# Linear attention on one core: output additions inside the next tile's attention, and values projected ahead of the router difference

## The chip, the cores and the metric

The kernel runs on 1 core of one Trainium2 chip. The metric is the device time of one execution in microseconds (us). The engines of the core work side by side, each through its own list of instructions in order, and wait for each other on semaphores: TensorE (PE) does the matmuls and the transposes, VectorE (DVE) the elementwise work and the reductions, ScalarE (ACT) the activations and most copies out of PSUM, GpSimd (POOL) a few elementwise products, and SyncE (SP) issues the transfers.

## What is computed

The program is a stack of two layers; the change touches only the last stage, the linear attention at the end of the second layer. It takes x (512 positions, a batch of 4 that here plays the part of the sequence, 512 channels), and computes, cut to what matters:

```
x = silu(x_prev * conv_w[:, 0] + x * conv_w[:, 1])     # x_prev: one step back among the 4
q = silu(x @ Wq);  k = x @ Wk;  v = x @ Wv;  g = x @ Wg
q = rotary(q);  k = rotary(k)
logits = einsum('bhld,hdr->bhlr', v, router_w)         # 2 routes for each of 16 heads
scores = softmax(logits);  onehot = one_hot(argmax(scores), 2)
# q is weighed by its score and by 1 / (how often its route came so far), k by its route
qk = einsum('bhld,bhmd->bhlm', q_exp, k_exp) * HDK ** -0.5, lower triangle kept
o = qk @ v
o = (o - mean(o)) / sqrt(var(o) + eps)                 # for each head
out = x_in + (silu(g) * o) @ Wout
```

A sequence has only 4 steps, so the attention itself is elementwise work over 4 x 4 pairs. With two routes only the difference of the two logits is needed; it is a matmul with a 512 x 16 matrix made from Wv and router_w.

## The kernel before, in words

`linear_attention` cuts the 512 positions into 4 tiles (t = 0 to 3) of 128, one position on each partition. L is 4 (the steps), NC is 4 (blocks of 128 channels), JT is 4 (the tiles). The order of the work on each engine is written out by hand; nothing schedules it. What follows names the parts by their functions.

PE, `project(t, first, stop)`: 13 uses of a PSUM bank for a tile. Use 0 is the router difference ("d", L1937, 16 matmuls of 16 columns), then 4 for the values ("v", 512 columns, 4 matmuls each), 4 for queries and keys ("k"), 4 for the gates ("g"), all on L1942. They go round four banks, and a use waits until the bank's last content was copied out (f_pf). fp32 matmuls stand as two records each in the trace, so 16 of them are a row "x32". `output(t)` transposes the attention's result f_ot (L1952), waits for the copies of the transposes (f_te), and multiplies by Wout in 4 blocks m = 0 to 3 (L1960). These go into two banks in turn, so that block m has to wait until block m - 2 was added and its bank is free:

```
if t or m >= 2:
    pe.wait_ge(f_out, ZERO + t * NC + m - 1)
```

PE's list is: project(0), project(1), then for t = 2 and 3 the router, values and keys of t, output(t - 2), the gates of t; and at the end output(2), output(3).

DVE, `attend(t)`: sign and size of the router difference (L2115, L2116), the rotation (L2123 to L2128), counts (L2130 to L2136), the products of queries and keys (L2145, L2146) and their scaling (L2148 to L2151), `convolve(t + 2)` where there is such a tile (L2075 to L2087), then the weighed sums of the values into f_ot (L2162 to L2174), which may only overwrite f_ot once PE has transposed tile t - 1 (a wait on f_t). Then the normalization: sums (L2187, L2189), subtraction of the mean (L2191), sums of squares (L2196; the squares are ACT's, L2014), the reciprocal of the deviation (L2206), and two halves of the product with the gates (L2209), each after POOL's product of its half (L1915); these let PE transpose (f_o). `add(t, m)` (L2094) adds block m of output(t) to x, and so frees its bank; it counts up f_out. Before the change the additions of tile t - 1 stand at these places: blocks 0 and 1 at the end of attend(t), blocks 2 and 3 in attend(t + 1) between L2136 and L2145; in the last tile all four of tile 2 are spread inside attend(3).

ACT copies each use out of its bank (`evict`), computes the first sigmoid (`sigmoid`, L1979), the SiLU of the convolved input (`silu`, L1984), `score` (L2008), `squares` (L2014, L2016) and the copies of the transposes (`turned`, L2025), in a list written out by hand.

The first use waits also for f_w2: the 512 x 16 matrix of the router difference is made by DVE in `router` (L2101 to L2107), after convolve(0) and before convolve(1).

Of the kernel before, what the change touches and what calls it, by code (L numbers as in the profile page):

```python
# [21 lines left out]
ZERO = 1  # L22
# [1809 lines left out]
def linear_attention(nc, io, g):  # L1832
# [7 lines left out]

    USES = ["d"] + ["v"] * L + ["k"] * L + ["g"] * L
    ROUTER, VALUES, KEYS, GATES, END = 0, 1, 1 + L, 1 + 2 * L, 1 + 3 * L
    f_in, f_g, f_sig, f_r, f_cv, f_xs, f_own, f_o, f_std, f_sc, f_d, f_st, f_var, f_out = (
# [6 lines left out]
    with ExitStack() as st:  # L1850
# [28 lines left out]
        with nc.Block() as block:  # L1879
# [39 lines left out]
            def _(pe):  # L1919
                def project(t, first, stop):  # L1920
                    if first == 0:
                        pe.wait_ge(f_xs, ZERO + t + 1)
                    x = xs[t % 2]
                    for use in range(first, stop):
                        i = t * END + use
                        if t == 0 and use in (ROUTER, VALUES, KEYS, GATES):
                            if use == ROUTER:
                                pe.wait_ge(f_w2, ZERO + L + 2)
                            else:
                                pe.wait_ge(f_wt[use // L], ZERO + 16)  # L1930
                        if i >= 4:
                            pe.wait_ge(f_pf, ZERO + i - 3)
                        ps = ps_p[i % 4]
                        if USES[use] == "d":
                            for l in range(L):
                                for c in range(NC):
                                    mm = pe.matmul(ps[:, l * HEADS:(l + 1) * HEADS], x[:, l * NC + c, :], w2[:, c, :],  # L1937
                                                   start=c == 0, stop=c == NC - 1)
                        else:
                            w, l = {"v": wv, "k": wqk, "g": wg}[USES[use]], (use - 1) % L  # L1940
                            for c in range(NC):
                                mm = pe.matmul(ps[:], x[:, l * NC + c, :], w[:, c, :], start=c == 0, stop=c == NC - 1)  # L1942
                        mm.then_inc(f_p, 1)
# [19 lines left out]

                project(0, ROUTER, END)
                project(1, ROUTER, END)
                pe.wait_ge(f_wt[3], ZERO + 16)
                for t in range(2, JT):
                    project(t, ROUTER, GATES)
                    output(t - 2)
# [5 lines left out]
            def _(act):  # L1975
# [10 lines left out]
                def evict(t, first, stop):  # L1986
                    for use in range(first, stop):
                        i = t * END + use
                        act.wait_ge(f_p, ZERO + i + 1)
                        if use == ROUTER and t >= 3:  # L1990
                            act.wait_ge(f_o, ZERO + (t - 2) * 2)
                        if use == GATES and t >= 2:
                            act.wait_ge(f_o, ZERO + (t - 1) * 2)
                        ps, l = ps_p[i % 4], (use - 1) % L
                        if USES[use] == "d":
# [34 lines left out]
                sigmoid(1)  # L2030
                evict(0, ROUTER, VALUES)
                silu(1)
                evict(0, VALUES, GATES)
                score(0)
                evict(0, GATES, END)
                sigmoid(2)
                evict(1, ROUTER, KEYS)
                silu(2)
# [3 lines left out]
                score(1)  # L2042
                evict(2, ROUTER, KEYS)
                sigmoid(3)
# [5 lines left out]
                score(2)  # L2050
                evict(3, ROUTER, GATES)
                turned(1)
# [8 lines left out]
            def _(dve):  # L2061
# [48 lines left out]
                def attend(t):  # L2110
                    V, QK = v[t % 3], qk[t % 3]
                    last = t == JT - 1

                    dve.wait_ge(f_pf, ZERO + t * END + VALUES)
                    own(dve.tensor_scalar(K["sel"], dd[t % 3][:], 0.0, None, ALU.is_gt))  # L2115
# [21 lines left out]

                    if t >= 2:
                        add(t - 2, 2)
                        add(t - 2, 3)  # L2140
                    for l in range(L):
# [32 lines left out]
                    do(dve.tensor_tensor(o[:, 3, :], vw[:, 0, :], vw[:, 1, :], ALU.add))  # L2174
                    if last:
                        add(t - 1, 0)
# [9 lines left out]
                    for half in range(2):  # L2186
                        own(dve.tensor_reduce(K["mu"][:, some[half]], part(o, half), AX.X, ALU.add))  # L2187
                    own.sync()
                    do(dve.tensor_scalar(K["mu"], K["mu"], 1.0 / HV, None, ALU.mult))  # L2189
                    for half in range(2):  # L2190
                        dve.tensor_tensor(part(o, half), part(o, half), wide(K["mu"], half), ALU.subtract).then_inc(f_d, 1)  # L2191
                    if last:
                        add(t - 1, 1)
                    for half in range(2):
# [4 lines left out]
                        else:  # L2199
                            own(ins)  # L2200
                    if last:
                        add(t - 1, 2)
                    if last:
                        add(t - 1, 3)
                    dve.wait_ge(f_std, ZERO + t + 1)
                    do(dve.reciprocal(K["rs"], K["std_"]))  # L2206
                    for half in range(2):
                        dve.wait_ge(f_gp, ZERO + t * 2 + half + 1)
                        dve.tensor_tensor(part(o, half), part(gate[t % 2], half), wide(K["rs"], half), ALU.mult  # L2209
                                          ).then_inc(f_o, 1)  # L2210
                    if t and not last:
                        add(t - 1, 0)
                        add(t - 1, 1)

# [75 lines left out]
```

## Time and profile before

| | |
|---|---|
| time, median of 3 runs | 2462.71 us (2458.48 to 2463.92) |
| the profiled execution: its own time | 2463.2 us |
| its span in the trace | 2461.6 us |
| the stage that is changed | from 2138.7 us to the end, some 323 us |

The profile is one execution. Its times run from the start of its span. A row of the trace names the line, the operation, what is written and what is read; the bracket behind it says how long the engine had nothing to do before and which instruction ended that.

### The profile page before, as it was taken

Reading aid. Unit: us, or ns where it says so; the run is one execution under the profiler, and the core shown is the slowest. Engines: PE = TensorE matmul, PEld = TensorE weight load, DVE = VectorE, ACT = ScalarE, POOL = GpSimd, SP = SyncE. Lnnn points to the kernel's source line nnn. Section 1 sums busy time; section 2 is a strip of 40 time slices with the busy share of each in tenths; the row PEclk is TensorE's granted clock in tenths of the full one; section 3 lists DMA queues with packets and bytes.
Section 4 is the critical chain, followed back from the end, with each engine's and each line's share of the span. In section 5 each row is a group of like instructions: output and inputs, shape, how many; then the busy total and the mean of one; then the engine's idle time right before and its main releaser. Section 6 shows DMA issues by size and latency. Waiting matters only on the chain. (4 is left out here: it accounts for less than half of the span.)

```text
span 2461.6 us, 34193 instructions
## 1 busy us (share of the span) xinstructions
PE 2098.5 (85%) x11722; PEld 1178.2 (48%) x11723; DVE 1633.8 (66%) x2169; ACT 1065.0 (43%) x2036; POOL 599.3 (24%) x411
## 2 busy tenths in 40 slices
PE   0579998986799978989989999967989989599777
PEld 0245554543363435545545555643645656354333
DVE  8699999993133116878878882126657869747755
ACT  1266666663120003434434442214868879533221
POOL 0000000000111721010010000056667889600000
PEclk9989999996899999999999999987889989889889
DMA  2513040311200536264263232166111112310001
GB/s 98 201 44 138 26 138 27 121 31 39 106 1 5 205 120 210 94 220 161 94 216 128 96 98 72 60 208 175 31 36 36 45 39 58 102 50 16 17 0 51
DMA packets 115049, 222.38 MB, mean 90 GB/s; under 512 B 11760, under 2 KB 28656, under 8 KB 114928
## 3 DMA queue, kind: packets, MB, share of 16 engines
q1 hardware_dynamic: 95216, 152.58, 18.7%
q0 software_dynamic: 19712, 68.17, 8.0%
q8 instruction: 78, 1.28, 0.2%
q14 instruction: 43, 0.35, 0.0%
HBM read 140.89 MB, written 79.82 MB: 90 GB/s over the span
## 5 line engine op out<-in xcount | busy, mean ns | idle before, releaser
L1793 DVE TENSOR_TENSOR_SCAN v_h<-v_dA,bank 128x512 f32<-128x512 f32 x256 | 293.6, 1203 | 100.0 <-PE bank L1580 73.3
L1484 POOL TENSOR_TENSOR v_hC<-v_h,v_c 128x1024 f32<-128x1024 f32 x128 | 300.3, 2368 | 87.1 <-DVE v_h L1793 66.5
L1200 PE MATMUL bank<-wg,xgT 128*128 x640 | 211.9, 475 | 28.4 <-DMA wd<-in_WdT 28.4
L1221 PE MATMUL bank<-wd,hT 128*128 (+1 forms) x480 | 221.3, 596 | 9.2 <-DVE hT L1295 9.2
L1206 PE MATMUL bank<-wu,xgT 128*128 x640 | 202.9, 460 | 0.0
L1200 PEld LDWEIGHTS bank<-wg,xgT 128*128 128x128 f32 x640 | 125.0, 196 | 123.1 <-issue 74.9
L1711 ACT ACTIVATE v_dA<-v_delta,v_A 128x512 f32<-128x512 f32 x256 | 163.4, 711 | 0.7
L655 ACT ACTIVATE prob<-bank,nmax 128x128 f32<-128x128 f32 (+3 forms) x256 | 131.5, 530 | 41.8 <-DVE nmax L731 41.8
L1257 ACT ACTIVATE xgT<-bank 128x512 f32<-128x512 f32 x80 | 47.8, 597 | 233.2 <-PE bank L1193 233.2
L169 POOL TENSOR_TENSOR wka_p<-wka_eu,wka_f 128x512 f32<-128x512 f32 x28 | 36.8, 1316 | 436.3 <-ACT wka_eu L164 436.3
L1206 PEld LDWEIGHTS bank<-wu,xgT 128*128 128x128 f32 x640 | 115.7, 191 | 51.4 <-issue 0.7
L491 PE MATMUL bank<-at_r,at_wq 128*128 128x512 f32 x128 | 62.9, 636 | 78.8 <-DMA at_wq<-in_Wq 78.8
L1221 PEld LDWEIGHTS bank<-wd,hT 128*128 128x128 f32 (+1 forms) x480 | 85.1, 190 | 90.3 <-issue 90.0
L542 PE MATMUL bank<-ident,prob 128*128 128x128 f32 x640 | 97.5, 294 | 34.4 <-ACT prob L655 32.9
L665 ACT ACTIVATE probT<-bank 128x512 f32<-128x512 f32 (+1 forms) x176 | 90.1, 559 | 77.0 <-PE bank L542 40.9
L1578 PE MATMUL bank<-ident,v_sc 128*128 128x128 f32 x512 | 110.2, 299 | 13.1 <-ACT v_bd L1701 9.6
L731 DVE TENSOR_REDUCE nmax<-bank 128x1 f32<-128x128 f32 (+3 forms) x256 | 106.2, 477 | 10.5 <-PE bank L524 10.3
L542 PEld LDWEIGHTS bank<-ident,prob 128*128 128x128 f32 x640 | 78.8, 151 | 70.7 <-ACT prob L655 48.8
L918 PE MATMUL bank<-m_R,sg 128*128 128x512 f32 (+3 forms) x192 | 89.5, 610 | 26.0 <-DMA sd<-in_SdT 23.8
L1578 PEld LDWEIGHTS bank<-ident,v_sc 128*128 128x128 f32 x512 | 61.7, 148 | 100.9 <-DVE v_h L1793 54.5
L216 DVE RECIPROCAL wkb_back<-wkb_df 128x256 f32<-128x256 f32 x64 | 107.7, 1724 | 1.1
L1168 POOL DMA_DIRECT2D wg<-in_WgT x16 | 12.4, 775 | 368.0 <-PE bank L1221 270.4
(343 smaller groups left out, 4201.6 us busy)
## 6 DMA issues: line engine op xcount, KB each, us to landing
Xe_scratch<-zeros SPq DMA_DIRECT2D x16, 1280.0 KB, 11.6
xg<-Xe_scratch SPq DMA_DIRECT2D x80, 256.0 KB, 2.8
Ye_scratch<-ys SPq DMA_DIRECT2D x80, 256.0 KB, 2.0
v_c<-C_scratch SPq DMA_DIRECT2D x64, 256.0 KB, 3.2
wg<-in_WgT POOLq DMA_DIRECT2D x16, 704.0 KB, 5.7
wu<-in_WuT POOLq DMA_DIRECT2D x16, 704.0 KB, 7.1
wkb_f<-in_f SPq DMA_DIRECT2D x32, 256.0 KB, 2.8
wd<-in_WdT POOLq DMA_DIRECT2D x16, 512.0 KB, 7.7
```

What stands on the lines that cost most here:

```text
L216: own(dve.reciprocal(db[:, half], w["df"][:, half]))
L542: mm = pe.transpose(ps_t[q % 2][:, at:at + P], prob[hh][:, kb * P:kb * P + P], ident[:])
L655: act.activation(prob[hh][:, 0:n], ps_s[hh][:, 0:n], ACT.Exp, bias=nmax[:, hh:hh + 1], accum_out=rsum[grp % 2][:, qt, hh:hh + 1]).then_inc ...
L665: act.activation(probT[w % RING][:, 0:n], ps_t[q % 2][:, 0:n], ACT.Copy).then_inc(a_te, 1)
L731: dve.tensor_reduce(nmax[:, heads], banks[:, heads, 0:n], AX.X, ALU.max, negate=True).then_inc(a_nm, 1)
L1200: mm = pe.matmul(ps_g[p][:, 0:I], xgT[p][:, c, :], wg[:, bass.ds(par * GW + c * I, I)], start=c == 0, stop=c == NC - 1)
L1206: mm = pe.matmul(ps_u[p][:, 0:I], xgT[p][:, c, :], wu[:, bass.ds(par * GW + c * I, I)], start=c == 0, stop=c == NC - 1)
L1221: mm = pe.matmul(ps_y[:], hT[p][0:w, j, :], wd[0:w, bass.ds(par * DW + j * C, C)], start=j == 0, stop=j == len(IJ) - 1)
L1484: pool.tensor_tensor(hC[m % 2][:, two, :], h[m % 2][:, two, :], ring[m % RING][:].rearrange("p (o t) -> p o t", o=1).to_broadcast([P, 2, T ...
L1578: pe.transpose(there, scaled[m % 2][:, tt, c * P:c * P + P], ident[:])
L1711: act.activation(dA[m % 2][:, c, :], delta[b % 2][:, c, :], ACT.Exp, scale=A[:, c, n:n + 1]).then_inc(v_da, 1)
L1793: dve.tensor_tensor_scan(h[m % 2][:, c, :], dA[m % 2][:, c, :], ps_d[k % FILLS][:], 0.0, ALU.mult, ALU.add).then_inc(v_h, 1)
```

## The change

Two things are done. The four additions of tile t - 1 now stand inside attend(t) for each t from 1 on: block 0 after the weighed sums, block 1 after the sums of the mean, block 2 after the subtraction, block 3 after the sums of squares. And the four value projections of a tile come ahead of the router difference, on PE and in ACT's list of copies alike.

```
-    USES = ["d"] + ["v"] * L + ["k"] * L + ["g"] * L
-    ROUTER, VALUES, KEYS, GATES, END = 0, 1, 1 + L, 1 + 2 * L, 1 + 3 * L
+    USES = ["v"] * L + ["d"] + ["k"] * L + ["g"] * L
+    VALUES, ROUTER, KEYS, GATES, END = 0, L, 1 + L, 1 + 2 * L, 1 + 3 * L
+    ROW = [*range(L), 0, *range(L), *range(L)]
...
-                project(0, ROUTER, END)
-                project(1, ROUTER, END)
+                project(0, VALUES, END)
+                project(1, VALUES, END)
...
-                    project(t, ROUTER, GATES)
+                    project(t, VALUES, GATES)
...
-                evict(0, ROUTER, VALUES)
+                evict(0, VALUES, KEYS)
                 silu(1)
-                evict(0, VALUES, GATES)
+                evict(0, KEYS, GATES)
...
 def attend(t):
-                    dve.wait_ge(f_pf, ZERO + t * END + VALUES)
+                    dve.wait_ge(f_pf, ZERO + t * END + KEYS)
...
-                    if t >= 2:
-                        add(t - 2, 2)
-                        add(t - 2, 3)
...
                     do(dve.tensor_tensor(o[:, 3, :], vw[:, 0, :], vw[:, 1, :], ALU.add))
-                    if last:
+                    if t:
                         add(t - 1, 0)
...
                         own(dve.tensor_reduce(K["mu"][:, some[half]], part(o, half), AX.X, ALU.add))
+                    if t:
+                        add(t - 1, 1)
...
                         dve.tensor_tensor(part(o, half), part(o, half), wide(K["mu"], half), ALU.subtract).then_inc(f_d, 1)
-                    if last:
-                        add(t - 1, 1)
+                    if t:
+                        add(t - 1, 2)
...
-                    if last:
-                        add(t - 1, 2)
-                    if last:
+                    if t:
                         add(t - 1, 3)
...
-                    if t and not last:
-                        add(t - 1, 0)
-                        add(t - 1, 1)
```

The first place is DVE in attend(1), from the last two weighed sums to the start of attend(2). f_ot is the attention's result, f_mu, f_var_ and f_rs are the sums of the normalization, f_xo is the output with x added. Before:

```order
L2173 TENSOR_TENSOR f_vw<-f_vw 128x1024
L2174 TENSOR_TENSOR f_ot<-f_vw 128x512
L2187 TENSOR_REDUCE f_mu<-f_ot 128x32 x2
L2189 TENSOR_SCALAR f_mu<-f_mu 128x64
L2191 TENSOR_TENSOR f_ot<-f_ot,f_mu 128x1024 x2
L2196 TENSOR_REDUCE f_var_<-f_vw 128x32 x2
L2206 RECIPROCAL f_rs<-f_std_ 128x64
L2209 TENSOR_TENSOR f_ot<-f_gate,f_rs 128x1024 x2
L2094 TENSOR_TENSOR f_xo<-X,bank 128x4x128 x2
L2115 TENSOR_SCALAR f_sel<-f_dd 128x64
```

And with the change, from the last weighed sum:

```order
L2171 TENSOR_TENSOR f_ot<-f_vw 128x512
L2095 TENSOR_TENSOR f_xo<-X,bank 128x4x128
L2184 TENSOR_REDUCE f_mu<-f_ot 128x32 x2
L2095 TENSOR_TENSOR f_xo<-X,bank 128x4x128
L2188 TENSOR_SCALAR f_mu<-f_mu 128x64
L2190 TENSOR_TENSOR f_ot<-f_ot,f_mu 128x1024 x2
L2095 TENSOR_TENSOR f_xo<-X,bank 128x4x128
L2195 TENSOR_REDUCE f_var_<-f_vw 128x32 x2
L2095 TENSOR_TENSOR f_xo<-X,bank 128x4x128
L2203 RECIPROCAL f_rs<-f_std_ 128x64
L2206 TENSOR_TENSOR f_ot<-f_gate,f_rs 128x1024 x2
```

The line numbers shift by a few. The first addition moved from behind the product with the gates to ahead of the sums of the mean, and blocks 2 and 3, which stood in the next tile, are here too.

The second place is PE at the start of the stage, tile 0 and the first use of tile 1 (f_w2t is the router's matrix, f_wv, f_wqk and f_wg the weights, f_xst the convolved input). Before:

```order
L1937 MATMUL bank<-f_w2t,f_xst 128x16 x16
L1942 MATMUL bank<-f_wv,f_xst 128x512 x16
L1942 MATMUL bank<-f_wqk,f_xst 128x512 x16
L1942 MATMUL bank<-f_wg,f_xst 128x512 x16
L1937 MATMUL bank<-f_w2t,f_xst 128x16 x16
```

With the change:

```order
L1943 MATMUL bank<-f_wv,f_xst 128x512 x16
L1938 MATMUL bank<-f_w2t,f_xst 128x16 x16
L1943 MATMUL bank<-f_wqk,f_xst 128x512 x16
L1943 MATMUL bank<-f_wg,f_xst 128x512 x16
L1943 MATMUL bank<-f_wv,f_xst 128x512 x16
```

The values now stand ahead of the router's small matmuls, in all four tiles.

## Rows read from the trace of the kernel before

**Rows 1.** Waits from 2138 to 2462 us: total, times, longest.

```profile
PE bank L1960 <- DVE f_xo L2094: 32.6, 4, 14.7
PE bank L1937 <- DVE f_w2t L2107: 23.4, 1, 23.4
...
DVE f_ot L2162 <- PE bank L1952: 38.5, 3, 30.6
...
DVE f_rs L2206 <- ACT f_std_ L2016: 1.3, 3, 0.4
```

**Rows 2.** Timeline of PE: start, duration, what [idle before, what ended it].

```profile
2156.82 6.98 PE L1937 MATMUL bank<-f_w2t,f_xst 128*128 128x16 f32 x32 [23.44 <-DVE f_w2t L2107]
...
2206.75 3.64 PE L1937 MATMUL bank<-f_w2t,f_xst 128*128 128x16 f32 x32
...
2251.52 3.64 PE L1937 MATMUL bank<-f_w2t,f_xst 128*128 128x16 f32 x32
...
2287.65 7.11 PE L1960 MATMUL bank<-f_oT,f_wo 128*128 128x512 f32 x16 [0.83 <-ACT f_oT L2025]
2309.42 9.44 PE L1960 MATMUL bank<-f_oT,f_wo 128*128 128x512 f32 x16 [14.67 <-DVE f_xo L2094]
...
2388.67 9.08 PE L1960 MATMUL bank<-f_oT,f_wo 128*128 128x512 f32 x16 [14.75 <-DVE f_xo L2094]
...
2441.45 13.97 PE L1960 MATMUL bank<-f_oT,f_wo 128*128 128x512 f32 x32 [0.79 <-ACT f_oT L2025]
```

**Rows 3.** Timelines of ACT and DVE (one row each) at the stage's start.

```profile
2151.44 1.91 ACT L1984 ACTIVATE f_xst<-f_xst 128x2048 f32<-128x2048 f32 x1 [8.19 <-DVE f_xst L2087]
...
2152.05 2.29 DVE L2104 TENSOR_TENSOR f_vw<-f_wv,f_oT 128x2048 f32<-128x2048 f32 x1
```

**Rows 4.** Timeline of DVE, tiles 1, 2 and 3.

```profile
2286.92 0.69 DVE L2162 TENSOR_TENSOR f_ot<-f_v,f_dots 128x512 f32<-128x512 f32 x1 [6.90 <-PE bank L1952]
...
2297.07 2.35 DVE L2187 TENSOR_REDUCE f_mu<-f_ot 128x32 f32<-128x1024 f32 x2
...
2302.03 2.36 DVE L2196 TENSOR_REDUCE f_var_<-f_vw 128x32 f32<-128x1024 f32 x2
...
2308.69 1.27 DVE L2094 TENSOR_TENSOR f_xo<-X,bank 128x512 f32<-128x512 f32 x2
2309.89 0.18 DVE L2115 TENSOR_SCALAR f_sel<-f_dd 128x64 f32<-128x64 f32 x1
...
2319.43 1.22 DVE L2094 TENSOR_TENSOR f_xo<-X,bank 128x512 f32<-128x512 f32 x2
...
2334.91 0.23 DVE L2150 SCALAR_TENSOR_TENSOR f_fl<-f_sc_,f_rc 128x64 f32<-128x64 f32 x1 [7.08 <-ACT f_sc_ L2008]
2335.17 0.42 DVE L2151 TENSOR_TENSOR f_dots<-f_dots,f_fl 128x256 f32<-128x256 f32 x1
...
2366.17 0.69 DVE L2162 TENSOR_TENSOR f_ot<-f_v,f_dots 128x512 f32<-128x512 f32 x1 [30.57 <-PE bank L1952]
...
2415.51 0.69 DVE L2162 TENSOR_TENSOR f_ot<-f_v,f_dots 128x512 f32<-128x512 f32 x1 [1.04 <-PE bank L1952]
...
2435.62 0.69 DVE L2094 TENSOR_TENSOR f_xo<-X,bank 128x512 f32<-128x512 f32 x1 [0.94 <-PE bank L1960]
...
2436.80 2.36 DVE L2209 TENSOR_TENSOR f_ot<-f_gate,f_rs 128x1024 f32<-128x1024 f32 x2
```

**Rows 5.** Timeline of POOL, tile 1.

```profile
2301.05 5.50 POOL L1915 TENSOR_TENSOR f_gate<-f_ot,f_gate 128x1024 f32<-128x1024 f32 x2 [63.46 <-DVE f_ot L2191]
```

**Rows 6.** Windows, PE alone: stretch, length, busy, granted clock, DMA.

```profile
2156.80:2163.60 6.80, 6.79 (x32) 0.50 0.53 130
...
2255.00:2259.50 4.50, 4.50 (x9) 0.62 0.00 0
...
2416.20:2420.00 3.80, 3.80 (x5) 0.55 0.00 0
...
2424.90:2441.40 16.50, 9.62 (x33) 1.00 0.22 64
```

More of the change, by code:

```diff
@@ L1939, in project @@
                         else:
-                            w, l = {"v": wv, "k": wqk, "g": wg}[USES[use]], (use - 1) % L
+                            w, l = {"v": wv, "k": wqk, "g": wg}[USES[use]], ROW[use]
                             for c in range(NC):
@@ L1989, in evict @@
                         act.wait_ge(f_p, ZERO + i + 1)
-                        if use == ROUTER and t >= 3:
+                        if use == VALUES and t >= 3:
                             act.wait_ge(f_o, ZERO + (t - 2) * 2)
@@ L1993, in evict @@
                             act.wait_ge(f_o, ZERO + (t - 1) * 2)
-                        ps, l = ps_p[i % 4], (use - 1) % L
+                        ps, l = ps_p[i % 4], ROW[use]
                         if USES[use] == "d":
@@ L2036, in _ @@
                 sigmoid(2)
-                evict(1, ROUTER, KEYS)
+                evict(1, VALUES, KEYS)
                 silu(2)
@@ L2042, in _ @@
                 score(1)
-                evict(2, ROUTER, KEYS)
+                evict(2, VALUES, KEYS)
                 sigmoid(3)
@@ L2050, in _ @@
                 score(2)
-                evict(3, ROUTER, GATES)
+                evict(3, VALUES, GATES)
                 turned(1)
@@ L2111, in attend @@
                     V, QK = v[t % 3], qk[t % 3]
-                    last = t == JT - 1
-                    dve.wait_ge(f_pf, ZERO + t * END + VALUES)
+                    dve.wait_ge(f_pf, ZERO + t * END + KEYS)
                     own(dve.tensor_scalar(K["sel"], dd[t % 3][:], 0.0, None, ALU.is_gt))
```

## Prediction

> **What bounds the kernel now.** I read the waits of the last stage first, then the timelines of PE and DVE side by side, then the granted clock. The changed stage has no loop that would hide where time goes, so each idle stretch can be followed to what ended it. The waits [rows 1] name two places where PE stands still: for f_xo, the additions, 32.6 us in four waits, the longest 14.7, and for f_w2t, the router's matrix, 23.4 us once. DVE waits too, 38.5 us, for the transposes. Who sets the end changes from stretch to stretch. From 2156.8 to 2294.8 PE works almost without a gap [rows 2], so whatever moves its start moves all of that. In output(0) it stops 14.67 us because block 2 needs the bank of block 0, and the addition that frees it stands behind DVE's whole normalization: the weighed sums end at 2297.07, the addition starts at 2308.69 [rows 4]. DVE then waits 7.08 us for a score and 30.57 us for PE's transposes before the weighed sums of tile 2 at 2366.17 [rows 4], so PE's lost time is the path there. The same stop, 14.75 us, comes in output(1). After that DVE and PE are nearly level: DVE waits 7 us for the score behind the gates, and at 2415.51 only 1.04 us for the transposes. From 2415.5 on DVE's chain sets the end, up to the first product with the gates at 2436.80, and then output(3), 13.97 us of PE at the full clock.
>
> **The start.** PE's first use can now run as soon as the first SiLU is through: 2151.44 + 1.91 = 2153.35 against 2156.82 [rows 2, 3]. The weights Wv are there, since DVE's product reads them at 2152.05 without a wait. The router's matrix is ready when PE starts now, at 2156.8, long before four value projections are done (13.7 us; one use or block takes 13.97 / 4, 3.43 us and some start-up). That is 3.4 us. The second part is the clock. Project(0) takes 2206.75 - 2156.82 = 49.93 us, project(1), with the same matmuls, 2251.52 - 2206.75 = 44.77 [rows 2]; tile 0 pays 5.16 us because all of the router's small matmuls pass at a granted clock of 0.50, the 1.2 GHz level [rows 6], and the clock rises only in the values behind them. Where 512-column matmuls come first after an idle time, two blocks take 9.44 and 9.08 us instead of 7.11 [rows 2]: 2.33 and 1.97 us lost, 2.15 in the mean. So 5.16 - 2.15 = 3.0 us more are saved, if the small matmuls that now come fourth don't pull the clock down: 6.4 us together. Bounds: 3.4 with nothing of the clock, 6.4.
> The Trainium skill ("TensorE: Matmul & The Clock Gate", What's actually happening) says that the slow level is the default and that activity releases it. [...]
> What else the new order touches is covered: ACT's sigmoid(1), as large as the SiLU of 1.91 us, is over before the first values are done; silu(1) now comes behind the router's copy, at 2153.4 + 13.7 + 2.2 + 3.5 = 2173 and so is over before 2177, and PE wants it when project(0) is over, 2200. DVE's attend(0) needs all of values, difference and keys in either order.
>
> **Tile 1, output(0).** Times here are those of the old trace, before the 6.4 us are taken off. add(0, 0) can start at 2297.07. PE started 2309.42 - 2308.69 = 0.73 us after the addition's start, so now at 2297.80: 11.62 us earlier, the gap falls from 14.67 to 3.0 us. Block 3 needs add(0, 1), which comes 0.61 (one addition, half of 1.22 [rows 4]) and 2.35 us (sums of the mean) later and ends at 2300.7; block 2 ends at 2297.8 + 3.4 = 2301.2, so no wait. With the gap short the clock has no reason to be at 0.50 for these blocks, which is another 2.33 us. Sum 13.95. Block 3 ends at 2304.7. DVE's sums of squares, 2.36 us from 2302.03 on [rows 4], are pushed back by three additions, 1.8 us, so that it reaches add(0, 3) at 2306.2 and doesn't wait.
> On DVE, the two additions ahead of the subtraction push POOL's two products back by 1.2 us, and so the second product with the gates. The other two stand in time in which DVE waited: 0.44 us for f_std [rows 1], and until POOL's 5.50 us [rows 5] are over. So attend(2) starts where it did, 2309.9, and has lost the 1.22 us of add(0, 2) and add(0, 3) at 2319.43. DVE has 37 us to spare before tile 2's weighed sums, so PE alone decides there: they start at 2366.17 - 13.95 = 2352.2.
>
> **Tile 2 to tile 3.** Here DVE becomes the path. From the weighed sums of a tile to the next attend: 2309.89 - 2286.92 = 22.97 us, the same with four additions as with two (above). From there to the score: 2334.91 - 7.08 - 2309.89 = 17.94, less 1.22 for the additions gone: 16.7. Then 0.7 us of scaling (0.23 and 0.42 us, and what lies between them). Sum 40.4 us. The old distance is 2415.51 - 2366.17 = 49.34, so 8.9 us more are saved. PE would be ready sooner. Its blocks 2 and 3 start 10.15 + 0.73 us behind the weighed sums' start at 2352.2, as in tile 1, so they are over at 2370.0 and the gates at 2383.7; before, the gates ended at 2388.67 + 9.08 + 13.7 = 2411.5 and DVE had its transposes 4 us later, so now at 2387.8, against DVE at 2392.6. The 4.8 us between them are where the rest of the second 14.75 us goes: it is hidden behind DVE, and clock losses in output(1) cost nothing.
>
> **The end.** From weighed sums to the first product with the gates in tile 3: 2436.80 - 2415.51 = 21.3 us before, which held 0.94 us of waiting for the last block [rows 4]. Block 3 was late because add(2, 1), which frees its bank, stood behind the subtraction; it now stands ahead of it, and add(2, 3) finds its block done: 0.7 us saved. But PE is now idle some 4 us ahead of the last transposes (blocks 2 and 3 of output(2) are done 10.9 + 6.9 us behind the weighed sums' start, the first product with the gates 20.6 + 1.2), and output(3) may start at the slow level. Two rows bound this: a stretch of transposes with pauses was followed by a clock of 0.55, and 16.5 us of which only 9.62 were busy went by at 1.00 [rows 6]. So 0 to 2.3 us; I take 2.0, as 4 us of idle are longer than any pause in that second stretch.
>
> **Sum.** 6.4 + 13.95 + 8.9 + 0.7 - 2.0 = 27.95 us. The profiled execution took 2463.2 us (its span in the table above: 2461.6), and 2463.2 - 27.95 = 2435.3. The median of the runs shown is 0.5 us below it: 2434.8.
>
> **What isn't priced by a row.** Whether PE's clock falls in a pause of 3 us, and whether it falls in the router's matmuls. After those of tile 2 it was 0.62 for 4.5 us [rows 6], a loss of 4.5 x 0.38 = 1.7 us in the values behind them; after those of tiles 1 and 3 it wasn't. I leave one such loss in, as it was. It could be none (-1.7) or, with tile 0's now at the full clock too, and the pause in output(0), up to four or five (+6.8).
>
> **Rivals.**
> (1) The clock takes back a part. Each of the new short pauses and each of the router's groups is followed by a slow stretch of 1.7 to 2.3 us. For it: the fall at 2255 [rows 6] without any pause. Against it: two of three groups passed without one. Four more losses: 2434.8 + 7 = about 2442. Chance 0.14.
> The Trainium skill (same page, A second HAM failure mode: psum-queue depth-cycling) describes just that: short idles between groups of matmuls, as banks are handed round, make the clock go up and down. By that rule the two outputs with their pauses of 3 us would be slow again, and the result nearer to 2442.
> (2) The start gives nothing, as something else holds project(0) or its follower: only the 11.62 + 2.33 + 8.9 + 0.7 - 2 = 21.5 us are left, 2441. Speaks against it: PE had no gap in 130 us behind its start. Chance 0.05.
> (3) The early additions don't free PE. If block 3 or the gates wait on DVE anyway, the lost 14.7 us only move, and what is left is the start, 2456. Against it: DVE idles 37 us in tile 2. Chance 0.03.
> (4) Slower: the router's matmuls between values and keys hold the clock at 0.50 in each tile. All matmuls behind them would take twice their time; the four tiles' keys and gates are some 110 us at the full clock. It decides from the point where more than 28 us of loss come together, 56 us at the slow level; a quarter more, 35 us of loss, would give 2470. Against it: the clock returned within 4.5 us each time. Chance 0.02.
> The forecast has the rest, 0.76, with a range of its own of 2431 to 2439.
>
> **Numbers.** A measurement of this kernel tells no more than about 0.2%, 5 us, from no change. The forecast and rivals 1 and 2, and almost all of 3, are faster by more than that: 0.96. Same 0.02, slower 0.02. The range for 8 in 10: from 2430.5 (no loss of the clock at all, 2463 - 30 - 1.7 would be 2431) to 2441.5, which takes in half of rivals 1 and 2.
>
> **What the changed profile would show.** PE's first matmul at about 2153.4, on the values, the clock at 1.00 within some 5 us of it, project(1) starting near 2200.3. Waits of PE for f_xo of about 3 us in output(0) and output(1), and some 8 us in output(2), where DVE is late. Weighed sums of tile 2 near 2346, of tile 3 near 2386, the latter released by DVE's own chain and not by the transposes. The last matmuls some 28 us earlier. The prediction is wrong if DVE waits inside the normalization for add(t - 1, 3), if PE still stands over 10 us between blocks 1 and 2 of tiles 0 and 1, or if the granted clock is low in more than three stretches of the stage.

## The result

The changed kernel takes 2442.88 us in the median of five runs (2436.97 to 2448.56), against 2462.71 us before. The ratio is 0.992, with a 95% interval of 0.9903 to 0.9937: 19.8 us faster, where 27.9 us were forecast, and 1.4 us beyond the upper end of the range. The two stops of PE shrank as forecast; TensorE's clock took a part of the gain back.

Two lines of the page of the changed kernel. Its span is 23.2 us shorter than before, while PE, with the same 11722 matmuls, is busy 2.6 us longer (2098.5 us before).

```profile
span 2438.4 us, 34195 instructions
...
PE 2101.1 (86%) x11722; PEld 1176.3 (48%) x11723; DVE 1632.8 (67%) x2169; ACT 1064.7 (44%) x2036; POOL 599.9 (25%) x411
```

Not all of these 23.2 us are the change's. The stage opens with ACT's table load for the first sigmoid. Its row in the trace of the kernel before:

```profile
2138.75 1.28 ACT L1979 ACT_TABLE_LOAD   x1 [18.79 <-PEq L96]
```

and in that of the changed one:

```profile
2135.99 1.28 ACT L1980 ACT_TABLE_LOAD   x1 [18.77 <-PEq L96]
```

So 2.76 us had already come together in stages that are the same code. That is the spread between executions: in the fourteen profiles below this instruction starts between 2134.72 and 2141.82 us. The stage itself, from this instruction to the end of the span, is 2461.6 - 2138.75 = 322.85 us before and 2438.4 - 2135.99 = 302.41 us after: 20.4 us, in agreement with the medians. Below, this length of the stage is used to compare profiles, and medians to compare kernels. A stage length is that of one execution, a median that of five to eight, and the kernel before has one profile only.

The timeline of PE in the changed kernel (start, duration, what, idle before), the rows that answer to [rows 2], and two behind the router's matmuls:

```profile
2150.19 15.95 PE L1943 MATMUL bank<-f_wv,f_xst 128*128 128x512 f32 x32 [19.56 <-ACT f_xst L1985]
2165.98 3.64 PE L1938 MATMUL bank<-f_w2t,f_xst 128*128 128x16 f32 x32
...
2197.02 13.90 PE L1943 MATMUL bank<-f_wv,f_xst 128*128 128x512 f32 x32
...
2259.01 15.68 PE L1943 MATMUL bank<-f_wqk,f_xst 128*128 128x512 f32 x32
...
2277.91 7.11 PE L1961 MATMUL bank<-f_oT,f_wo 128*128 128x512 f32 x16 [0.83 <-ACT f_oT L2026]
2288.08 10.11 PE L1961 MATMUL bank<-f_oT,f_wo 128*128 128x512 f32 x16 [3.06 <-DVE f_xo L2095]
...
2325.49 4.34 PE L1938 MATMUL bank<-f_w2t,f_xst 128*128 128x16 f32 x32
2329.67 16.65 PE L1943 MATMUL bank<-f_wqk,f_xst 128*128 128x512 f32 x32
...
2359.73 10.12 PE L1961 MATMUL bank<-f_oT,f_wo 128*128 128x512 f32 x16 [3.13 <-DVE f_xo L2095]
...
2401.75 9.59 PE L1961 MATMUL bank<-f_oT,f_wo 128*128 128x512 f32 x16 [6.38 <-DVE f_xo L2095]
...
2418.18 13.97 PE L1961 MATMUL bank<-f_oT,f_wo 128*128 128x512 f32 x32 [0.73 <-ACT f_oT L2026]
```

The two stops of 14.7 us are pauses of 3.06 and 3.13 us now, as forecast. But the two blocks behind each take 10.1 us where 7.1 is the full speed, and even where the long stop stood ahead of them they took only 9.44 and 9.08 [rows 2]. And in tile 3 the router's small matmuls and the keys behind them take 4.34 and 16.65 us instead of 3.64 and 13.98. The granted clock of such stretches (windows of PE alone: stretch, length, busy, granted clock, DMA):

```profile
2285.00:2288.00 3.00, 0.02 (x1) 0.88 0.00 0
2288.00:2294.40 6.40, 6.32 (x8) 0.52 0.01 3
2325.50:2329.70 4.20, 4.20 (x34) 0.82 0.00 0
2329.70:2334.80 5.10, 5.10 (x7) 0.50 0.00 0
```

The clock falls to 0.50, the 1.2 GHz level, still within the pause, and stays there for the first six microseconds of the blocks behind it. Beside the router it falls although PE is busy throughout (4.20 of 4.20 us).

DVE in the changed kernel, rows that answer to [rows 4]:

```profile
2277.19 0.69 DVE L2159 TENSOR_TENSOR f_ot<-f_v,f_dots 128x512 f32<-128x512 f32 x1 [9.06 <-PE bank L1953]
...
2287.34 0.69 DVE L2095 TENSOR_TENSOR f_xo<-X,bank 128x512 f32<-128x512 f32 x1
...
2294.79 0.69 DVE L2095 TENSOR_TENSOR f_xo<-X,bank 128x512 f32<-128x512 f32 x1 [1.41 <-PE bank L1961]
...
2298.22 0.69 DVE L2095 TENSOR_TENSOR f_xo<-X,bank 128x512 f32<-128x512 f32 x1 [0.49 <-PE bank L1961]
...
2348.85 0.69 DVE L2159 TENSOR_TENSOR f_ot<-f_v,f_dots 128x512 f32<-128x512 f32 x1 [29.68 <-PE bank L1953]
...
2366.45 0.69 DVE L2095 TENSOR_TENSOR f_xo<-X,bank 128x512 f32<-128x512 f32 x1 [1.43 <-PE bank L1961]
...
2390.86 0.69 DVE L2159 TENSOR_TENSOR f_ot<-f_v,f_dots 128x512 f32<-128x512 f32 x1
...
2412.57 2.36 DVE L2206 TENSOR_TENSOR f_ot<-f_gate,f_rs 128x1024 f32<-128x1024 f32 x2
```

The addition of block 0 stands 10.15 us behind the start of the weighed sums, as forecast. DVE has to wait 1.4 us at the third addition and 0.5 at the fourth, because blocks 2 and 3 come slowly; and the weighed sums of tile 3 have no wait ahead of them: DVE's own chain decides there, as forecast.

### The profile page after: what moved, and what is told of

Read it like the earlier page. It is cut to its first block and busy times, and to the rows that moved or that the text cites. A ratio compares the mean times of both kernels' runs of the same rounds, so it can differ in the third digit from the quotient of the medians.

```text
span 2438.4 us, 34195 instructions
## 1 busy us (share of the span) xinstructions
PE 2101.1 (86%) x11722; PEld 1176.3 (48%) x11723; DVE 1632.8 (67%) x2169; ACT 1064.7 (44%) x2036; POOL 599.9 (25%) x411
## 6 DMA issues: line engine op xcount, KB each, us to landing
Xe_scratch<-zeros SPq DMA_DIRECT2D x16, 1280.0 KB, 11.8
```

## The experiments

Two theories stood against each other for the missing 7.5 us. **The clock**: the gain is lost in stretches at the slow level behind the short pauses and beside the router's matmuls. **The waits**: it is lost because DVE now stands inside the normalization for PE's blocks, whatever the clock. The table has the lost microseconds of PE at each place (duration less that at the full clock: 13.98 behind the router, 7.1 for two blocks, 17.3 for the router and the keys together) and the length of the stage in the profile of each kernel (the columns of the outputs are the two blocks behind the pause); then the median of its timed runs, with the ratio to the kernel before, timed together with it. The kernel before had medians of 2460.5 to 2462.7 us in these groups, so medians of different groups are compared by what each gained.

| kernel | router, tile 2 | output(0) | router, tile 3 | output(1) | output(2) | stage us | median us | ratio, 95% |
|---|---|---|---|---|---|---|---|---|
| before | 1.7 | 2.3 | 0 | 2.0 | two separate blocks | 322.85 | 2462.71 | |
| changed | 1.7 | 3.0 | 3.4 | 3.0 | 2.5 | 302.41 | 2442.88 | 0.992 (0.9903 to 0.9937) |
| changed, again | 1.7 | 3.0 | 3.4 | 3.0 | 2.5 | 302.87 | 2441.33 | 0.9912 (0.9893 to 0.993) |
| changed, third | 0 | 1.7 | 3.4 | 2.9 | 2.4 | 299.51 | 2443.60 | 0.9921 (0.9896 to 0.9947) |
| additions only | 0 | 1.7 | 3.4 | 2.9 | 2.5 | 306.26 | 2444.25 | 0.9919 (0.9901 to 0.9937) |
| values first only | 1.7 | 2.4 | 0 | 2.0 | two separate blocks | 316.31 | 2452.84 | 0.9964 (0.9952 to 0.9977) |
| unread matmuls in the pauses | 1.7 | 0 | 0 | 0 | 0 | 295.48 | 2431.77 | 0.9876 (0.9858 to 0.9893) |
| gates in the pauses | 1.7 | 0 | 0 | 0 | 3.0 | 291.94 | 2428.21 | 0.9868 (0.985 to 0.9886) |
| router spread | 0 | 1.7 | 0 | 0 | 1.4 | 292.68 | 2429.56 | 0.9874 (0.9855 to 0.9892) |
| gates in the pauses and router spread | 0 | 0 | 0 | 0 | 2.1 | 288.34 | 2426.77 | 0.9862 (0.9843 to 0.988) |
| the same, all pauses filled | 0 | 0 | 0 | 0 | 0 | 287.73 | 2423.65 | 0.9844 (0.9825 to 0.9862) |
| later by one matmul | 1.7 | 0 | 0 | 1.7 | 2.4 | 295.56 | (2435.20, one run) | |
| later by one, again | 1.7 | 0 | 0 | 1.7 | 2.5 | 295.45 | 2432.59 | 0.9878 (0.9856 to 0.99) |
| later by two matmuls | 1.7 | 1.7 | 0 | 0 | 3.1 | 298.55 | (2436.93, one run) | |

Some losses have no column. At the start each kernel with the values first loses some 2 us, and the two with the router first 5.2 and 5.4. Blocks 0 and 1 of output(2), ahead of its pause, lose 1.7 us in the kernel before, with the values first only, with unread matmuls in the pauses, with the gates there, and with two matmuls more; with both edits they lose 2.5, with all pauses filled 2.7. The last transposes lose up to 1.2 us.

**The additions alone.** The change with the old order of the projections:

```
-    USES = ["v"] * L + ["d"] + ["k"] * L + ["g"] * L
+    USES = ["d"] + ["v"] * L + ["k"] * L + ["g"] * L
```

> The additions are moved as in the change; the router difference stays ahead of the values. Theory of the clock (the missing part of the gain went to TensorE's slow level behind the short pauses): PE's pause between blocks 1 and 2 of output(0) is again 3 us, and the two blocks behind it take 9.4 to 10.1 us instead of 7.1; the kernel is 12 to 15 us faster than before. Theory of the waits (DVE now stands inside the normalization for PE's blocks, whatever the clock): the same pause, but 7.1 us for the blocks, and DVE still waits over 1 us at the third addition; gain of similar size. By the prediction on record it would be 21.5 us faster.

Measured: 16.7 us faster than before in the median, 16.6 in the stage; the clock theory had said 12 to 15, the prediction 21.5. The clock's losses are there with the old order too:

```profile
2294.11 8.83 PE L1961 MATMUL bank<-f_oT,f_wo 128*128 128x512 f32 x16 [3.06 <-DVE f_xo L2095]
...
2316.51 4.41 PE L1938 MATMUL bank<-f_w2t,f_xst 128*128 128x16 f32 x32
2320.77 16.57 PE L1943 MATMUL bank<-f_wv,f_xst 128*128 128x512 f32 x32
```

The third addition of tile 1 doesn't wait at all here, and yet 5.1 us are missing between the weighed sums of tile 1 and those of tile 2 (70.39 us where 65.30 were forecast): the 1.7 of output(0) and the 3.4 beside the router. It isn't the additions' waits that set them.

**The order alone.** The kernel before, with the values ahead of the router difference on PE and in ACT's list.

> Only the order of the projections is changed; the additions stand as before. Both theories: PE starts 3.4 us earlier in the stage and project(0) takes some 3 us less, so 6 to 7 us faster than before, with the two stops of 14.7 us untouched. If the gain is under 3 us, then something behind project(0) holds what it gives.

Measured: 8.2 us in the median (interval 5.7 to 11.8), 6.5 in the stage. The start is worth what was forecast, and the long stops stay 14.67 and 14.74 us:

```profile
2150.50 16.10 PE L1943 MATMUL bank<-f_wv,f_xst 128*128 128x512 f32 x32 [19.78 <-ACT f_xst L1985]
...
2300.16 9.50 PE L1961 MATMUL bank<-f_oT,f_wo 128*128 128x512 f32 x16 [14.67 <-DVE f_xo L2095]
```

The two parts together are 16.6 + 6.5 = 23.1 us of the stage, and the change as a whole 20.0 to 23.3 in its three profiles: they add up, within what the clock does.

**Unread matmuls in the pauses.** Extra work in the time in which PE stood:

```
+    if m == 2 and t < JT - 1:
+        for c in range(8 if t == JT - 2 else 4):
+            pe.matmul(ps_t[0][:], wo[:, c % NC, 0:P], oT[:, c % NC, :], start=True, stop=True)
     if t or m >= 2:
         pe.wait_ge(f_out, ZERO + t * NC + m - 1)
```

> The changed kernel, with matmuls that nobody reads put into the pauses between blocks 1 and 2: four of 512 columns in output(0) and output(1), eight in output(2). They are extra work of 3.4 and 6.9 us in time in which PE had nothing to do. Theory of the clock: the granted clock stays at 1.00 there, the two blocks behind take 7.1 us instead of 10.1, DVE's waits of 1.4 us at the third addition are gone, and the kernel is 3 to 6 us faster than the changed one (3.0 in output(0), 1.6 on DVE's path in tile 2, up to 1 in tile 3, less the 0.4 us by which four matmuls are longer than the pause). Theory of the waits: no gain, or 1 to 2 us slower, as the added matmuls delay block 2.

Measured: 29.2 us faster than before, and a stage of 295.48 us, 6.9 us shorter than that of the changed kernel's first profile: somewhat more than the 3 to 6 expected. (By the medians, each against the kernel before, it is 29.2 against 19.8, 9.4 us.) PE does 4 x 3.43 = 13.7 us of work more and the kernel is faster. Its windows in output(0), and beside the router of tile 3:

```profile
2283.80:2287.20 3.40, 3.40 (x9) 1.00 0.00 0
2287.20:2294.10 6.90, 6.90 (x18) 1.00 0.01 2
2321.50:2325.00 3.50, 3.50 (x33) 1.00 0.00 0
2325.00:2338.80 13.80, 13.80 (x34) 1.00 0.00 0
```

The clock stays at 1.00, the blocks take 7.03 us, and DVE's third addition finds its block done:

```profile
2292.21 0.68 DVE L2098 TENSOR_TENSOR f_xo<-X,bank 128x512 f32<-128x512 f32 x1
```

This speaks for the clock: the order of the additions is unchanged, and the waits went away with the slow stretches. But the pause itself is gone here too; the kernel with one matmul more, below, parts the two. It didn't come free at the end: output(3) took 16.39 us here instead of 13.97.

**Useful work in the pauses.** The first gate projection of the tile in place of the unread matmuls:

```
-    output(t - 2)
-    project(t, GATES, END)
+    output(t - 2, lambda: project(t, GATES, GATES + 1))     # called ahead of block 2
+    project(t, GATES + 1, END)
```

> The changed kernel, with the first gate projection of tile t, useful work of 3.4 us, moved from behind output(t - 2) into the pause between its blocks 1 and 2. Theory of the clock: as with the useless matmuls the clock stays at 1.00, and in output(0) the 3 us of pause are now filled with work that PE has to do anyway, so PE gains 3 us of pause and 3 us of clock before tile 2's weighed sums, and the kernel is 5 to 8 us faster than the changed one. Theory of the waits: only the pause is gained, 2 to 3 us.

Measured: a stage of 291.94 us, 10.5 us shorter than that of the changed kernel, and 32.8 us faster than before in the median, where the changed kernel had gained 19.8: 13.0 us more. More than the 5 to 8 expected: the 3.4 us beside the router in tile 3 are gone too, which neither theory had put there. Its PE rows, and DVE's weighed sums of tiles 2 and 3:

```profile
2287.01 3.60 PE L1943 MATMUL bank<-f_wg,f_xst 128*128 128x512 f32 x8
2290.44 7.03 PE L1963 MATMUL bank<-f_oT,f_wo 128*128 128x512 f32 x16
```

```profile
2341.34 0.69 DVE L2161 TENSOR_TENSOR f_ot<-f_v,f_dots 128x512 f32<-128x512 f32 x1 [21.66 <-PE bank L1953]
...
2381.72 0.69 DVE L2161 TENSOR_TENSOR f_ot<-f_v,f_dots 128x512 f32<-128x512 f32 x1
```

The distance between the two is 40.38 us. The prediction had 40.4 for DVE's chain without waits; the changed kernel needed 42.01.

**The router spread.** The 16 small matmuls in groups of four behind the second, third and fourth values and in their old place:

```
+    if VALUES < use < ROUTER:
+        small(t, use - 1)
```

> The changed kernel, with the 16 small matmuls of the router difference no longer together: four each stand behind the second, third and fourth values and in their old place. The same work, and the pauses in the outputs stay. If the falls of the clock beside the router's matmuls come from these standing together, the losses of 1.7 us in tile 2 and 3.4 us in tile 3 are gone: 5 us faster than the changed kernel, with the blocks behind the pauses still at about 10 us. If the falls beside the router in tile 3 only follow the pause in output(0), at most the 1.7 us of tile 2 are gained.

Measured: no loss beside the router in tiles 2 and 3, a stage of 292.68 us, 9.7 us shorter, and 11.8 us below the changed kernel timed beside it. That is more than the 5 us expected, because the pauses cost less too, although they were left as they were:

```profile
2292.58 8.83 PE L1971 MATMUL bank<-f_oT,f_wo 128*128 128x512 f32 x16 [3.06 <-DVE f_xo L2105]
...
2359.60 7.13 PE L1971 MATMUL bank<-f_oT,f_wo 128*128 128x512 f32 x16 [3.13 <-DVE f_xo L2105]
```

The same pause of 3.13 us cost 3.0 us in the changed kernel and nothing here. That was the first sign that the length of a pause doesn't decide what it costs. So the 9.7 us are not all the router's: the spread took away the 1.7 and 3.4 us beside it, and with these gone the later pauses also came at another time; how much of the rest that explains isn't shown.

**Both.**

> The changed kernel with both edits: the first gate projection in the pause between blocks 1 and 2, and the router's small matmuls spread among the values. By the clock theory no stretch at the slow level is left between the start and output(2): 1.7 us faster than with the gate projection alone, so some 9 to 12 us faster than the changed kernel, 31 to 33 us faster than before. If the spread matmuls cost start-up time of their own, it is no faster than with the gate projection alone.

Measured: a stage of 288.34 us, 33.8 us faster than before and 14.6 us below the changed kernel timed beside it, somewhat more than expected. All four falls of the table's first four columns are gone.

**Both, and the last pauses filled with unread matmuls.** Eight between blocks 1 and 2 of output(2), three ahead of the last transposes.

> As with both edits, and matmuls that nobody reads in the two pauses that are left: eight of 512 columns between blocks 1 and 2 of output(2), three before the last transposes. By the clock theory DVE's waits of 1.4 and 0.5 us at the last tile's additions are gone and the last transposes and output(3) run at 1.00: 2 to 3 us faster than with both edits. If the slow level there comes anyway, no change or up to 1 us slower.

Measured: 287.73 us and a median 3.1 us below the one before it; the profile shows only 0.6 us, with one slow stretch left behind the start, in output(2), its second transposes and blocks 0 and 1. It costs nothing: neither DVE's weighed sums of tile 3, at 2377.80 us, nor its addition of block 0, at 2387.94, wait for PE. The windows of PE:

```profile
2303.60:2334.70 31.10, 31.10 (x97) 1.00 0.00 0
...
2370.70:2380.30 9.60, 9.60 (x17) 0.72 0.01 2
2380.30:2416.90 36.60, 32.76 (x87) 1.00 0.10 29
```

It is the fastest version, at 2423.65 us, 37 us faster than before, though its times and those of the version without unread matmuls overlap (2420.0 to 2425.3 and 2423.4 to 2429.7). The version with both edits and no unread work, 2426.77 us, is the one to keep.

**The changed kernel again**, on the chip of the last three:

> The changed kernel itself, on the chip and in the call of the three others, for the comparison and to see whether the stretches at the slow level stand where they stood: 16 to 22 us faster than before; the blocks behind the pauses of output(0) and output(1) take 8.8 to 10.1 us.

Measured: 19.3 us faster than before, as expected. Its losses stand where they stood, to 0.1 us (10.11, 4.34 and 16.65, 10.12, 9.59).

**Later by one or two matmuls.** To see what the place in time is worth, matmuls of 512 columns that nobody reads stand ahead of output(0) and push what follows back by 0.86 us each (the blocks of output(0) by 0.75 and 1.60 us, as a wait for a copy gets shorter):

```
+    if t == 2:
+        for c in range(1):      # or 2
+            pe.matmul(ps_t[0][:], wv[:, c % NC, 0:P], wv[:, c % NC, :], start=True, stop=True)
     output(t - 2)
```

> The changed kernel, with one matmul of 512 columns that nobody reads ahead of output(0), so that all that follows on PE is 0.86 us later against tiles 0 to 2 and nothing else changes. If a pause of 3.1 us costs the same wherever it falls in time, the blocks behind the pauses take 10.1 us again, the router's group of tile 3 and the keys behind it lose 3.4 us, and the stage is 303.3 us long. If what a pause costs hangs on when it comes, one or more of these change by 1 us or more though the pauses keep their length.

> The same with two such matmuls, 1.7 us later. If the place in time doesn't matter: 304.1 us for the stage and the same losses as in the changed kernel. If it does: other losses than with one.

Measured: with one matmul more the stage is 295.56 us long instead of 302.4 to 302.9, with two 298.55. The pauses keep their length. PE's rows with one matmul more, from the second of two profiles of it, which agree to 0.1 us:

```profile
2288.78 7.13 PE L1961 MATMUL bank<-f_oT,f_wo 128*128 128x512 f32 x16 [3.06 <-DVE f_xo L2098]
...
2323.22 3.64 PE L1938 MATMUL bank<-f_w2t,f_xst 128*128 128x16 f32 x32
2326.71 13.98 PE L1943 MATMUL bank<-f_wqk,f_xst 128*128 128x512 f32 x32
...
2354.10 8.83 PE L1961 MATMUL bank<-f_oT,f_wo 128*128 128x512 f32 x16 [3.13 <-DVE f_xo L2098]
```

The first pause costs nothing here and the second 1.7 us; with two matmuls it is the other way round. The granted clock in the two pauses and in the blocks behind the second:

```profile
2285.70:2288.70 3.00, 0.03 (x1) 1.00 0.00 0
...
2351.00:2354.10 3.10, 0.00 (x0) 1.00 0.00 0
2354.10:2362.70 8.60, 8.60 (x16) 0.80 0.00 1
```

This kernel also parts the two theories. Its additions and its first pause are those of the changed kernel; apart from the shift only the clock differs. DVE's weighed sums of tile 1, the third addition behind them and the weighed sums of tile 2:

```profile
2277.90 0.69 DVE L2162 TENSOR_TENSOR f_ot<-f_v,f_dots 128x512 f32<-128x512 f32 x1 [9.81 <-PE bank L1953]
...
2293.99 0.68 DVE L2098 TENSOR_TENSOR f_xo<-X,bank 128x512 f32<-128x512 f32 x1
...
2343.22 0.69 DVE L2162 TENSOR_TENSOR f_ot<-f_v,f_dots 128x512 f32<-128x512 f32 x1 [24.98 <-PE bank L1953]
```

The third addition doesn't wait, and from tile 1 to tile 2 it takes 65.32 us; the prediction had 79.25 - 13.95 = 65.30 for full clock, and the changed kernel took 71.66.

**One matmul more, timed, beside the changed kernel.**

> The kernel with one matmul more ahead of output(0) again, timed this time. In its single look the stage was 295.6 us against 302.4 and 302.9 of the changed kernel. If that comes from the place in time of the pauses and is the same in each execution, it is 5 to 8 us faster than the changed kernel in the same call; if the clock's falls come at random, the two are the same in the median, and a second profile shows other losses than the first.

> The changed kernel once more, beside it. If the losses are the same in each execution: 10.1 us for the blocks behind the pauses of output(0) and output(1), and 3.4 us lost beside the router of tile 3, as in both of its earlier profiles.

Measured: 2432.59 us (2427.76 to 2433.71) against 2443.60 (2433.16 to 2446.59) timed beside it. One useless matmul makes the changed kernel 11 us faster in the median, more than the 5 to 8 expected. The stages in the profiles account for 4 us of it (against the third profile of the changed kernel, taken of one of its two fastest executions) to 7 us (against the first two); where the rest comes from stays open. Both profiles of the kernel with one matmul more have the same losses. The changed kernel's third profile does not quite: it lost nothing beside the router of tile 2 and 1.7 us instead of 3.0 in output(0), with a stage of 299.51 us. So the places of the falls mostly repeat for a kernel, and not always.

## Why the prediction was wrong

By its own steps, in microseconds of the stage:

| step | forecast | measured (first profile; before less after) |
|---|---|---|
| PE starts earlier, project(0) shorter | 6.4 | 3.87 + 3.10 = 6.97 |
| weighed sums of tile 1 to those of tile 2 | 13.95 | 79.25 - 71.66 = 7.59 |
| weighed sums of tile 2 to those of tile 3 | 8.9 | 49.34 - 42.01 = 7.33 |
| weighed sums of tile 3 to the first product with the gates | 0.7 | 21.29 - 21.71 = -0.42 |
| from there to the blocks of output(3) | -2.0 | 4.65 - 5.61 = -0.96 |
| sum | 27.95 | 20.5 |

**The start** was right in both parts. PE's first matmul stands 14.20 us behind the stage's opening instead of 18.07, and project(0) takes 46.83 us instead of 49.93. Of the 3.87 us gained by the first, 0.45 are not the change's: the first SiLU started 12.24 us behind the opening instead of 12.69. The rest is 3.42, where 3.4 were forecast. The order alone, measured apart, gives 6.5 us. The clock was to rise within 5 us; the first values take 15.95 us instead of 13.98, 2.0 us lost where 2.15 were taken.

**Tile 1 to tile 2** is the step that failed. Its first half, the gap from 14.67 to 3.0 us, came out to a tenth. What was wrong is the sentence "With the gap short the clock has no reason to be at 0.50 for these blocks". The blocks were to take 7.11 us and took 10.11, 3.0 more; and the router's matmuls of tile 3 with the keys behind them took 20.67 us instead of 17.31, 3.36 more. Together 6.36, just the difference of the step (13.95 - 7.59). With the pause filled both are gone, and with one matmul ahead of output(0), too: there the step comes out as forecast (65.32 us against 65.30). So its sum of waits was right, and the term that failed is the clock's: 2.33 us set down as a gain in output(0), and nothing set down for a fall beside the router of tile 3. The prediction named both as not priced by a row, and its sum has neither.

**Tile 2 to tile 3.** The sum for DVE's chain was right, as the kernel with gates in the pauses shows, but "clock losses in output(1) cost nothing" was not. PE was indeed early with the transposes; but inside the normalization the third and the fourth addition wait for blocks 2 and 3, and at half the clock these come 1.4 and 0.5 us late. The additions in their new places tie DVE's path to the pace of the blocks. In tile 3 it is the same, 0.9 and 0.5 us, which turns the forecast gain of 0.7 into a loss of 0.4. There the loss of 2.0 us that was set down for output(3) was instead 1.0, in the transposes. How far DVE's path follows the blocks can be read across the kernels with the change's additions: from the weighed sums of tile 2 to those of tile 3 it took 40.4 us in the six in which output(1) lost nothing, 40.7 where it lost 1.7, and 41.9 to 42.0 where it lost 2.9 to 3.0.

**The one loss left in** beside the router in tile 2 came as set down, in the first two profiles.

**The signs.** Two of the prediction's three signs of being wrong came: DVE waits inside the normalization for add(t - 1, 3), 0.49 us in each tile, and the clock is low in seven stretches (the start, beside the router of tiles 2 and 3, behind the pauses of the three outputs, and in the last transposes). The second says less than it seems: the kernel before had five already.

**The rivals.** The first, that the clock takes back a part, is what happened. It had 0.14. That its 2442 us are so near the measured 2442.9 is partly luck: it counted four more losses of 1.7 to 2.3 us behind every pause and router group, and in the first profile two of 3.0 and 3.4 us come on PE's path, with waits of DVE that it didn't have, while the router groups of tiles 0 and 1 lose nothing. What spoke against it, that two of three groups had passed without a fall, was read as if falls were rare. The kernels later by one and two matmuls show that they hang on where a stretch falls in time, and the change moved all of them. Its rule from the Trainium skill ("TensorE: Matmul & The Clock Gate", A second HAM failure mode: psum-queue depth-cycling) tells of a PE that idles briefly and often between its groups of matmuls, with a clock that goes up and down. The changed kernel's trace agrees in part: there is one pause of 3.06 us in the output, not many, with a granted clock of 0.52 in the 6.4 us behind it; with one matmul more the same pause passes at 1.00. The second and the third rival are refuted by the order alone (6.5 us) and by the pauses of 3 us. The fourth, slower, is too: in the changed kernel no slow stretch in which PE worked lasted longer than some 7 us.

The range reached to 2441.5 and left out most of this rival's own time. A case whose bounds were written down as "up to four or five" losses belonged in it: 2434.8 + 6.8 + the waits on DVE that follow.

## What to carry to other kernels

Shortening a stall of PE doesn't by itself give back the clock. In the eight profiles that left the pauses of 3 us in output(0) and output(1) open, 12 of these 16 pauses were followed by a loss of 1.7 to 3.0 us, so the gain is to be forecast with both ends. In the four profiles that filled them none of 8 places lost anything. Work that is due anyway filled them better than unread matmuls (10.5 against 6.9 us of the stage). In this kernel it also helped to spread the matmuls of 16 columns among large ones: no fall beside them in three profiles. And where a matmul more or less ahead of a stretch changes a kernel by 11 us in 2440, a difference of that size between two orders of work says little about the orders, before the granted clock of both has been looked at.

## What was not expected of the hardware

A pause of 3.06 us of PE in output(0) cost 3.0, 1.7 or 0 us of clock in kernels that are the same up to that point but for 0.86 or 1.7 us of shift. A pause of 3.13 us in output(1) cost 3.0, 1.7 or 0 as well. In the changed kernel the slow level was reached within the pause (0.88 in the mean over 3.0 us of it), with one matmul more only behind the second pause (1.00 within it, 0.80 in the blocks). It also came beside 3.5 us of matmuls of 16 columns without any pause: in each of the eleven profiles with the router's matmuls together at least one group had a fall within it or right behind it, in the three with them spread none. But the places vary by themselves: one profile of the changed kernel had none in tile 2 where two had one. The Trainium skill (same page, What's actually happening) says that the clock's monitor runs on by itself and doesn't start anew with the kernel's work, so that the same kernel finds it at another point from run to run. The runs agree in part: the shift by one matmul shows that the point in time matters, and the third profile of the changed kernel differs from the first two; but within a kernel the falls stood at the same places, to 0.1 us, in two of three profiles and in two of two with one matmul more, although the stage began at other times. Why they repeat so well stays open.
